# Edge sums of a graph kernel: one-hot as the stationary weight, 128-node spans, read-modify-write on GpSimd

### What is the reference?

```python
def L1(h, edge_index, edge_attr, ...):
    src, dst = edge_index
    e = relu(bn(edge_attr @ ee_w1 + ee_b1, ee_g1, ee_bb1)) @ ee_w2 + ee_b2
    agg_edge = segment_sum(e, dst, num_segments=N)      # N = 6250, 200000 edges
    h = h + agg_edge
    z = h + segment_sum(h[src], dst, num_segments=N)
    z = relu(bn(z @ mlp_w1 + mlp_b1, ...))
    return relu(bn(z @ mlp_w2 + mlp_b2, ...))
x = x + L0(relu(layernorm(x)), ...)                     # two graph convolutions
x = x + L1(relu(layernorm(x)), edge_index, edge_attr_16, ...)
```

### What was edited?

The one-hot spans 128 nodes instead of 64 and becomes the stationary weight; the message becomes the moving part, so each sum has nodes in partitions and features in columns. Both the one-hot and the messages are now `float32r`, and a message is held as two parts: what ScalarE writes, and the rest that VectorE computes from PSUM and the first part. One matmul moves both parts, 256 columns. VectorE joins the two halves of the sums (a copy and an addition of 128 x 512) into SBUF, and GpSimd adds the four tile sums into `acc_edge`, whose blocks of 128 columns are now turned: a new step `turn_edges` transposes them back, 49 transposes in 13 batches evicted by ScalarE, before `add_edges`. The number of edge groups falls from 220 to 208, and they are split 104 and 104 over the two passes. The rows with tile numbers and columns are loaded at the start of each pass, and four rows of node parameters at the start of each node stage, in place of loads in the first stage; the feature loads of the first eight groups stand among the table loads. The removal of the earlier loads and the renamed parameters are left out of the diff.

```diff
@@ -23,7 +23,7 @@
 
 WINDOW = 125
 WINDOWS = NODES // WINDOW
-EWIN = 64
+EWIN = 128
 EWINS = -(-NODES // EWIN)
 STEPS = TILES + EWINS - 1
...
@@ -1090,11 +1086,15 @@
             EDGE_GROUPS = len(groups)
             if groups:
                 attr_ring = sb(f"attr_ring{layer}", [P, 2, SUPER], F32, tail)
-                onehot = sb(f"onehot{layer}", [P, 2, 2 * GROUP, EWIN], F32, tail)
-                edge_msg = sb(f"edge_msg{layer}", [P, GROUP, 2, DIM], F32, tail)
+                onehot = sb(f"onehot{layer}", [P, 2, 2 * GROUP, EWIN], F32R, tail)
+                edge_msg = sb(f"edge_msg{layer}", [P, GROUP, 2, 2, DIM], F32R, tail)
+                tile_sums = sb(f"tile_sums{layer}", [P, GROUP, DIM], F32, tail)
+                wcol_row = sb(f"wcol_row{layer}", [1, EDGE_GROUPS * GROUP], I32, tail)
+                tile_row = sb(f"tile_row{layer}", [1, EDGE_GROUPS * GROUP], I32, tail)
                 s_attr = [sem(f"s_attr{h}_{layer}") for h in range(2)]
-                s_ones, s_prod, s_msg, s_hot, s_sums, s_adds = sems(
-                    *(f"edge_{n}{layer}" for n in ("ones", "prod", "msg", "hot", "sums", "adds")))
+                s_ones, s_prod, s_msg, s_rest, s_hot, s_sums, s_joined, s_low_sums, s_adds, s_cells = sems(
+                    *(f"edge_{n}{layer}" for n in ("ones", "prod", "msg", "rest", "hot", "sums", "joined", "low_sums",
+                                                   "adds", "cells")))
             pieces = [slice(at, at + size) for at, size in PIECES]
             NP = len(pieces)
...
@@ -1111,6 +1111,14 @@
                 src = raw[:, g % 2].bitcast(U8).rearrange("p (u s n c) -> p c s u n", u=GWIN, s=PAIRS, c=2)[
                     :, half, at - half * PAIRS:at - half * PAIRS + size]
                 return ring[:, n % CRING, 0:size].rearrange("p s (u n) -> p s u n", u=GWIN), src
+
+            def message(part, half):
+                return edge_msg[:, 2 * half:2 * half + 2, :, part, :]
+
+            def products(half):
+                return banks[:, 2 + 2 * half:4 + 2 * half, 0:2 * DIM].rearrange("p r (c d) -> p r c d", c=2)
+
+            summed = banks[:, 6:8, :].rearrange("p b (r q d) -> p (b r) q d", r=2, q=2)
 
             with nc.Block() as block:
...
@@ -1141,6 +1150,11 @@
 
                     with sp.If(is_sorted(sp) > 0):
                         tile_regs = [sp.alloc_register(f"tile{layer}_{k}") for k in range(GROUP)]
+                        if groups:
+                            cells = slice(groups[0] * GROUP, (groups[-1] + 1) * GROUP)
+                            for row, cells_of in ((wcol_row, wcol_dram), (tile_row, tile_dram)):
+                                sp.dma_start(row[:], cells_of.rearrange("j p -> (j p)")[cells].unsqueeze(0))\
+                                    .then_inc(s_cells, 16)
                         for k in range(NP):
                             if k >= TBUFS:
...
@@ -1151,10 +1165,10 @@
                             load_table(k)
                             if k < 2:
                                 load_raw(k)
-                                if groups:
-                                    load_features(k)
+                            if groups:
+                                load_features(k)
                         for n in range(CHUNKS_HERE):
-                            if 2 <= n < EDGE_GROUPS:
+                            if NP <= n < EDGE_GROUPS:
                                 load_features(n)
                             if n % NP == NP - 2 and n // NP + 2 < GROUPS:
...
@@ -1173,8 +1187,8 @@
 
 
                                 act.wait_ge(s_prod, e + 1)
-                                nc.scalar.activation(edge_msg[:].rearrange("p r c d -> p r (c d)"),
-                                                     banks[:, 2:6, 0:2 * DIM], ACT.Relu).then_inc(s_msg, 1)
+                                for h in range(2):
+                                    nc.scalar.activation(message(0, h), products(h), ACT.Relu).then_inc(s_msg, 1)
                             if n < CHUNKS_HERE:
                                 act.wait_ge(s_raw[g % 2], 16 * (g // 2 + 1))
...
@@ -1202,21 +1216,22 @@
                             dst_steps[:, at:at + GROUP, :].rearrange("p s c -> p (s c)").unsqueeze(2)
                             .broadcast_to([P, 2 * GROUP, EWIN]), ALU.is_equal).then_inc(s_hot, 1)
 
-                    def add_sums(e):
-                        at = groups[e] * GROUP
-                        dve.reg_load(col_regs, wcol_row[0:1, at:at + GROUP])
+                    def join_sums(e):
                         dve.wait_ge(s_sums, e + 1)
-                        for r in range(GROUP):
-                            col_at = dve.snap(col_regs[r], min_val=0, max_val=(EWINS - 1) * EWIN)
-                            part = acc_edge[:, bass.ds(col_at, EWIN)]
-                            if e or r:
-                                dve.wait_ge(s_adds, e * GROUP + r)
-                            v.tensor_tensor(part, part, bank[6 + e % 2][:, r * EWIN:(r + 1) * EWIN],
-                                            ALU.add).then_inc(s_adds, 1)
+                        if e >= 1:
+                            dve.wait_ge(s_adds, e * GROUP)
+                        v.tensor_copy(tile_sums[:], summed[:, :, 1, :]).then_inc(s_low_sums, 1)
+                        dve.wait_ge(s_low_sums, e + 1)
+                        v.tensor_tensor(tile_sums[:], tile_sums[:], summed[:, :, 0, :], ALU.add).then_inc(s_joined, 1)
+
+                    def low_parts(e):
+                        for h in range(2):
+                            dve.wait_ge(s_msg, 2 * e + h + 1)
+                            v.scalar_tensor_tensor(message(1, h), products(h), 0.0, message(0, h), ALU.max,
+                                                   ALU.subtract).then_inc(s_rest, 1)
 
                     with dve.If(is_sorted(dve) > 0):
                         if groups:
-                            col_regs = [dve.alloc_register(f"edge_col{layer}_{k}") for k in range(GROUP)]
                             v.memset(attr_ring[:], 1.0).then_inc(s_ones, 1)
                         for n in range(CHUNKS_HERE + 4):
...
@@ -1230,10 +1245,12 @@
                                                 ALU.subtract).then_inc(s_low, 1)
                             if g and k == 4 and g <= GROUPS - 1:
                                 add_group(g - 1)
+                            if 0 <= n - 4 < EDGE_GROUPS:
+                                join_sums(n - 4)
+                            if 0 <= n - 3 < EDGE_GROUPS:
+                                low_parts(n - 3)
                             if 0 <= n - 2 < EDGE_GROUPS:
                                 make_onehot(n - 2)
-                            if 0 <= n - 4 < EDGE_GROUPS:
-                                add_sums(n - 4)
                         if layer == 0:
 
...
@@ -1248,6 +1265,22 @@
                     if layer == 0:
                         with dve.Else():
                             v.memset(flags[:, 1:2], 0)
+
+                if groups:
+                    @block.gpsimd
+                    def _(pool):
+                        with pool.If(is_sorted(pool) > 0):
+                            col_regs = [pool.alloc_register(f"edge_col{layer}_{k}") for k in range(GROUP)]
+                            pool.wait_ge(s_cells, 32)
+                            for e in range(EDGE_GROUPS):
+                                pool.reg_load(col_regs, wcol_row[0:1, e * GROUP:(e + 1) * GROUP])
+                                pool.wait_ge(s_joined, e + 1)
+                                for r in range(GROUP):
+                                    col_at = pool.snap(col_regs[r], min_val=0, max_val=(EWINS - 1) * EWIN)
+                                    part = acc_edge[:, bass.ds(col_at, EWIN)]
+                                    if e or r:
+                                        pool.wait_ge(s_adds, e * GROUP + r)
+                                    nc.gpsimd.tensor_tensor(part, part, tile_sums[:, r, :], ALU.add).then_inc(s_adds, 1)
 
                 @block.tensor
...
@@ -1277,14 +1310,13 @@
                         last.then_inc(s_prod, 1)
 
                     def sum_messages(e):
-                        pe.wait_ge(s_msg, e + 1)
                         pe.wait_ge(s_hot, e + 1)
-                        if e >= 2:
-                            pe.wait_ge(s_adds, (e - 1) * GROUP)
+                        pe.wait_ge(s_rest, 2 * e + 2)
+                        if e >= 1:
+                            pe.wait_ge(s_joined, e)
                         for r in range(GROUP):
                             for c in range(2):
-                                last = nc.tensor.matmul(bank[6 + e % 2][:, r * EWIN:(r + 1) * EWIN],
-                                                        edge_msg[:, r, c, :], onehot[:, e % 2, 2 * r + c, :],
+                                last = nc.tensor.matmul(summed[:, r], onehot[:, e % 2, 2 * r + c, :], edge_msg[:, r, c],
```

(73 more changed lines are left out.)

### What did one profiled run look like?

The page is one execution under the profiler, slowest core; times in us unless marked ns, Lnnn a source line. Parts: engine busy times, 40 slices in busy tenths (PEclk is TensorE's granted clock), DMA queues, the critical chain, the costliest instruction groups (busy, mean ns, idle before and its releaser), DMA issues. The chain is left out here.

```text
span 3021.4 us, 49343 instructions
## 1 busy us (share of the span) xinstructions
PE 2090.9 (69%) x15249; PEld 1822.6 (60%) x15251; DVE 1507.1 (50%) x4011; ACT 1501.1 (50%) x1737; POOL 172.1 (6%) x98
## 2 busy tenths in 40 slices
PE   3841245555555556999999943999999922499961
PEld 1420133333333336999999943999999912499941
DVE  5974589999999982333333251333333056100001
ACT  0000101234566665666666723666666900599970
POOL 1584100000000000000000000000000010000000
PEclk9975589999999997999999976999999966799985
DMA  3321100011112224222222204222222220443303
GB/s 111 128 82 54 53 7 22 35 46 49 65 71 79 80 84 146 78 78 78 78 78 79 73 3 149 78 78 78 78 78 78 95 69 23 172 157 134 148 1 85
DMA packets 134266, 238.54 MB, mean 79 GB/s; under 512 B 24287, under 2 KB 109894, under 8 KB 127555
## 3 DMA queue, kind: packets, MB, share of 16 engines
q1 hardware_dynamic: 126580, 226.69, 21.5%
q0 software_dynamic: 7504, 9.47, 1.1%
HBM read 179.94 MB, written 56.06 MB: 78 GB/s over the span
## 5 line engine op out<-in xcount | busy, mean ns | idle before, releaser
L1264 PE MATMUL bank<-ring,parts 128*128 128x368 f32 x4998 | 909.3, 337 | 95.1 <-ACT ring L1187 75.3
L1264 PEld LDWEIGHTS bank<-ring,parts 128*128 128x128 f32 x4998 | 838.3, 190 | 124.6 <-issue 98.3
L1012 PE MATMUL bank<-hot_key,hot_low 128*128 128x400 bf16 x1968 | 405.0, 352 | 335.2 <-DVE hot_key L1031 285.4
L1031 DVE TENSOR_SCALAR hot_key<-key_iota,key_steps,worth_steps 128x400 bf16<-128x400 bf16 x1968 | 599.5, 379 | 0.0
L1187 ACT ACTIVATE ring<-raw 128x2208 fp32r<-128x2208 uint8 (+1 forms) x272 | 556.5, 2080 | 12.6 <-DMA raw<-counts 9.5
L1012 PEld LDWEIGHTS bank<-hot_key,hot_low 128*128 128x128 bf16 x1968 | 275.4, 145 | 465.3 <-issue 437.1
L1286 PEld LDWEIGHTS bank<-onehot,edge_msg 128*128 128x128 f32 x3520 | 427.0, 193 | 8.2 <-ACT edge_msg L1176 8.2
L1200 DVE TENSOR_TENSOR onehot<-node_iota,dst_steps 128x512 f32<-128x512 f32 x220 | 152.3, 692 | 555.0 <-PE bank L1286 554.9
L1286 PE MATMUL bank<-onehot,edge_msg 128*128 128x64 f32 x3520 | 421.2, 273 | 7.6 <-ACT edge_msg L1176 7.6
L1176 ACT ACTIVATE edge_msg<-bank 128x1024 f32<-128x1024 f32 x220 | 225.8, 1026 | 369.2 <-PE bank L1274 369.2
L960 ACT ACTIVATE staged<-bank 128x400 uint16<-128x400 f32 x391 | 196.2, 502 | 427.1 <-PE bank L1012 417.5
(11 more groups left out here) (215 smaller groups left out, 1129.3 us busy)
## 6 DMA issues: line engine op xcount, KB each, us to landing
raw<-counts SPq DMA_DIRECT2D x51, 2300.0 KB, 8.4
counts<-staged SPq DMA_DIRECT2D x97, 400.0 KB
attr_ring<-in_attr_tiles SPq DMA_DIRECT2D x880, 16.0 KB, 1.7
feat<-in_edge_attr SPq DMA_DIRECT2D x20, 625.0 KB
table<-nodes SPq DMA_DIRECT2D x3, 3125.0 KB
table_sb<-table SPq DMA_DIRECT2D x18, 384.0 KB, 3.5
nodes<-in_x SPq DMA_DIRECT2D x1, 3125.0 KB
x_rows<-in_x SPq DMA_DIRECT2D x1, 3125.0 KB
```

Source lines behind the costliest of these rows:

```text
L1012: last = nc.tensor.matmul(flat_banks[:, bass.ds(at, BLOCK)], hot_low[:, h, :, k], hot_key[:, h, k, :], start=False, stop=False, skip_group ...
L1031: last = v.tensor_scalar(hot_key[:, h, k, :], key_iota[:], key_steps[:, bass.ds(i * (2 * BATCH) + (h * BATCH + k), 1)], worth_steps[:, bas ...
L1264: last = nc.tensor.matmul(bank[g % 2][:, 0:GCOLS], parts[:, at + s, part, :], ring[:, n % CRING, s, :], start=(k == s == part == 0), stop= ...
```

### What were the times without the change?

| what | before |
|---|---|
| median of 3 runs | 3020.49 us (3020.35 to 3023.81) |
| profiled execution, its own time | 3023.17 us |
| profiled execution, span | 3021.4 us |
| mean granted TensorE clock | 0.895 |
| TensorE matmul busy | 2090.9 us (69%) |
| VectorE busy | 1507.1 us (50%) |
| ScalarE busy | 1501.1 us (50%) |
| GpSimd busy | 172.1 us (6%) |

### Faster or slower?

New time over old: 1.0312, so slower.

The changed kernel takes 3114.19 us (3112.41 to 3117.15), the kernel before 3021.48 us beside it; the ratio is 1.0312 (95% interval 1.0299 to 1.0325), 3.1% slower. The forecast was 2940 us.

The account below looks back on a forecast made before the run. VectorE's loop with TensorE's sums was to bound edge groups at 4.25 us, TensorE having set 4.58 us: 1116 to 1017 us, 99 us less; transposes add 12 us, late loads 5 us; 81 us less, 2940 us (2850 to 3030).

Parts of the forecast that it names:

- its step that failed: GpSimd, per edge group: an addition of 128 columns at 0.3 us plus a fixed part, four at about 2.2 us.
- the 2.8 us that VectorE leaves: Edge passes: time per group that VectorE's loop, put at 2.76 us, leaves for GpSimd's four additions.
- The branch that the prediction gave for this failure: GpSimd: additions of 0.9 us make joining and adding alternate in 5.1 us; 208 groups cost 177 us more, about 3115 us.
- the 4.25 us of the forecast: Round per edge group: VectorE's four passes 2.76 us, TensorE's sums 1.1 us, handovers some 0.4 us.
- five VectorE passes of 128x512: VectorE, per edge group: 0.69 us each like the one-hot, 3.45 us; four lie between one group's sums and the next.
- the late small loads: Small loads moved to later in the kernel: 5 us added.
- Its sum: Edge passes: 208 groups at 4.25 us and 64 bare chunks at 2.08 us, 1017 us; with additions, 81 us less overall.
- Eight matmuls of 256 columns: TensorE's edge sums, replacing sixteen matmuls: 0.12 to 0.16 us each, 1.0 to 1.3 us per group.
- The new transposes: Transposes with 13 evictions at half of 1.03 us each, plus their matmuls: 12 us added.

### Why was the prediction wrong?

The forecast was 81 us faster, 2940 us with a range to 3030; the kernel became 3.1% slower, 3114 us.

**The main cause: GpSimd's additions and VectorE's join alternate in one loop, and that loop sets the round.** A round is the time from one chunk with its edge group to the next; the join is VectorE's copy and addition that put the halves of the sums together. There is one buffer for the joined sums. VectorE may not write it before GpSimd has added the group before, and GpSimd may not start before VectorE has joined. Join 1.41 us, additions 3.13 us and two handovers of together 0.35 us make a round of 4.89 us, against 4.58 us before. With two buffers alone the round fell to 3.94 us where nothing else waited, and the kernel took 2989.09 us, 123 us less and 1% faster than before. The prediction saw this loop, and gave it as the way in which it could fail; its step that failed was that the four additions would take about 2.2 us, inside the 2.8 us that VectorE leaves. They took 3.13 us.

The branch that the prediction gave for this failure came to about 3115 us, and 3114 us was measured. That match is luck. The branch had every addition at 0.9 us and a round of 5.1 us, where three additions took 0.46 us, one took 1.22 us and the round 4.89 us; and some 57 us of the measured time came from the starts of the passes, which the branch did not have.

**Why the additions took longer: one of four is held while the one-hot runs.** Three take 0.46 us with 0.18 us between them, so four of them would take 2.38 us, which is close to the estimate. The one that meets the one-hot takes 1.22 us, and ends only after it. The one-hot has both of its inputs in SBUF. With one of them moved to PSUM, at the same size, all additions took 0.46 us, and the kernel 3005.23 us in a single run, 107 us less. Other VectorE instructions, which read one input from PSUM, run beside additions of 0.46 us in the same round. Without the 0.76 us the loop would be 4.13 us; in the run with the PSUM input it was 4.14 us, from 1405.38 us to the copy at 1409.52 us. That is near the 4.25 us of the forecast. The Trainium skill has the rule, in "SBUF — State Buffer", section "Who interferes with whom": a VectorE instruction with two SBUF inputs contends with a GpSimd instruction that reads SBUF. The trace agrees: 1.22 us beside such an instruction, 0.46 us without.

**The one-hot was sized wrongly.** The prediction took five VectorE passes of 128x512 at 0.69 us. A span of 128 nodes instead of 64 makes the one-hot 128x1024, 1.31 us. That adds little to VectorE's own path, because TensorE's sums of about 1.1 us run at the same time (with two buffers the two end within 0.1 us of each other), but it is the length for which GpSimd is held.

**A moved load was taken as free, and cost about 57 us.** The prediction counted the late small loads as 5 us and did not price the feature loads that now stand among the table loads. Its sum had every chunk at the steady round, though chunks 0 to 7 of a pass took 50 us already before, where seven rounds of 4.58 us are 32 us. They went from 50 to 79 us, in both passes. With the table loads ahead again, and nothing else altered, they took 41.3 us in the first pass and the kernel 3040.82 us, 71 us less. The reason is order alone: a table load behind feature loads that wait for TensorE, message rests on VectorE behind that table's parts, and TensorE's next products behind those rests, 13.7 us per chunk.

**What was right.** Eight matmuls of 256 columns took 1.11 us, from the first start to the next products (forecast 1.0 to 1.3); the sixteen before took 1.82 us by the same measure. The program issues eight per group in both kernels: as `f32` each stands twice in the trace, as `float32r` once. The new transposes took 9.0 us (forecast 12). With both faults out, the buffer and the load order, the kernel took 2919.25 us: the mechanism that the prediction described, eight cheap matmuls and a round near 4 us that VectorE sets, was there, and two waits hid it. That 2919 us is so close to the forecast is in part luck, because the load order of that run also starts each pass some 11 us faster than before.

**Smaller.** The node parameters loaded at their use delayed VectorE's first instruction of the two node stages by about 4 and 6 us (it came 6.2 and 7.6 us after the first matmul, before 2.1 and 1.7 us), 10 us in place of the 5 us of the forecast. The part of the last stretch beyond this and the transposes, some 4 us, was not taken apart.

### What carries over to other kernels?

Work moved to an idle engine is not off the path if one buffer hands it over: write down the loop of producer, handover, consumer, handover, and compare it with the round; a second buffer, if there is room, turns a sum into a maximum. Before VectorE and GpSimd are run side by side, look at where each VectorE instruction that overlaps has its inputs, and price the GpSimd work with the longest of those that read twice from SBUF. A load that waits for an engine must not stand in a queue ahead of loads that the same engine needs next.

### What did the runs show of the hardware?

The hold between the one-hot and an addition on GpSimd goes both ways, unevenly. In the changed kernel the one-hot takes 1.22 us while GpSimd is idle (at 1157.83 us of the span) and 1.31 us in the steady round, where an addition is under way when it starts: VectorE loses some 0.09 us, GpSimd 0.76 us. Where the one-hot starts 0.02 us ahead of the addition (at 1218.39 us) it takes 1.22 us, and the addition 1.52 us; there as in the steady round the addition ends 0.32 us after the one-hot. With one input in PSUM the one-hot takes 1.23 us beside the additions.

The serial start also held TensorE's clock at the lower of its two levels, 1.2 GHz. Busy time and granted clock (PEclk) of the stretches after and before:

```profile
1160.00:1215.00 55.00, 28.55 (x145) 25.14 (x144) 18.82 (x25) 15.36 (x20) 9.97 (x16) 0.50 0.12 34
```

```profile
1160.00:1215.00 55.00, 47.94 (x400) 45.92 (x400) 17.82 (x51) 30.99 (x32) 0.00 (x0) 0.83 0.24 76
```

After the change TensorE was busy for 28.55 of 55 us at a granted clock of 0.50, with pauses of 6.2 us and more in every chunk; twelve chunk matmuls span 4.05 us there and 2.27 to 2.29 us in the steady round, at 1.00, and the eight sums 2.04 us instead of 1.18 us. Before, it was busy for 47.94 us at 0.83. Over chunks 0 to 7 of the first pass the clock was 0.76 before, 0.53 after, and 0.79 with the table loads ahead alone.
